# First head's score maxima taken inside the attention prologue, statistics one chunk ahead, expert bias added on VectorE

### Which function is being tuned?

```python
# layer 0: Mamba block, then attention (16 heads of 8) and 16 experts, top 2, capacity 256
x = x + _L0_attn_ref(_layernorm(x), ...)
x = x + _L0_ffn_ref(_layernorm(x), ...)
# layer 1: causal attention (16 heads of 8), then 8 experts, top 2, and a shared one
x = x + _L1_attn_ref(_layernorm(x), Wq, Wk, Wv, Wo)
x = x + _L1_ffn_ref(_layernorm(x), ...)

# attention of both layers
scores = jnp.einsum('bhqd,bhkd->bhqk', q, k)      # q, k: 16 heads, 2048 tokens, 8 wide
scores = jnp.where(causal, scores, neg)
attn = jax.nn.softmax(scores, axis=-1)
ctx = jnp.einsum('bhqk,bhkd->bhqd', attn, v)

# experts of layer 0
h = jnp.einsum('ecd,edf->ecf', xin, fc1_w) + fc1_b[:, None, :]
h = jax.nn.gelu(h, approximate=False)
eout = jnp.einsum('ecf,efd->ecd', h, fc2_w) + fc2_b[:, None, :]
eout = eout * (1.0 - MOE_TOKEN_DROPOUT)           # 0.2
moe_out = jnp.einsum('tec,ecd->td', combine, eout)
```

### What does the change do?

The 72 rows of the first head are no longer loaded. TensorE makes them from the split parts by products with 0/1 matrices (`spread_rows`), chunk by chunk, and ScalarE copies them to SBUF. As soon as a chunk's rows are there, the first head's max pieces that need no later chunk run inside the prologue, through two PSUM banks; the 15 pieces that need the last chunk stay in the ring that follows. In layer 1 VectorE takes the next chunk's statistics ahead of the split of the current one. The v products move to another PSUM bank. The experts' second bias is loaded to all partitions and added by VectorE as it copies the result out; the 0.8 goes into the gates.

```diff
+        spread_rows = sb("spread_rows", [HD, 2, 3, 9 * HD], BF16)
...
+            e.memset(spread_rows[:, :, :, :], 0.0).then_inc(consts_zeroed, 1)
+            e.wait_ge(consts_zeroed, 9)
+            blocks = spread_rows[:, :, :, :].rearrange("p w i (r j d) -> p w i r j d", r=3, d=HD)
+            for w in range(2):
+                for i in range(3):
+                    e.tensor_copy(blocks[:, 0, i, i, :, :] if w == 0 else blocks[:, 1, i, :, i, :],
+                                  ident_bf[0:HD, 0:HD].unsqueeze(1).to_broadcast([HD, 3, HD])).then_inc(consts_ready, 1)
+        SPREADS = 19
...
+        def chunk_needed(n):
+            return max(i // 4 for i, _, _, _ in MAX_PIECES[n][0])
+        BY_CHUNK = [[n for n in range(NMAX) if chunk_needed(n) == c] for c in range(NC)]
+
+        def early_work(c):
+            rows_of = [[("rows", w, r) for w in range(2)] for r in range(NC)]
+            pieces = [("max", n, c) for n in BY_CHUNK[c]]
+            return rows_of[c] + (pieces if c < NC - 2 else pieces[:4] + rows_of[NC - 1] + pieces[4:])
+        EARLY_PARTS = [early_work(c) for c in range(NC - 1)]
+        EARLY = [x for part in EARLY_PARTS for x in part]
+        FIRST_RING = ([("max", n, 1) for n in BY_CHUNK[NC - 1]] + [("max", n, 2) for n in range(2)] + [("maxrow", 0, 1)]
                       + [("max", n, 2) for n in range(2, AHEAD_MAX)])
...
+                if L == 0 and r >= 2:
+                    order.append(("early", r - 2))
                 if L == 1 and r < NC:
                     order += [("q", r), ("k", r), ("v", r)]
+                    if r > 0:
+                        order.append(("early", r - 1))
...
-            s.parts = arena[:, 14:18, :].rearrange("p a n -> p (a n)").bitcast(BF16).rearrange("p (w i n) -> p w i n", w=2, i=4)
+            s.parts = arena[:, 15:18, :].rearrange("p a n -> p (a n)").bitcast(BF16).rearrange("p (w i n) -> p w i n", w=2, i=3)
...
-            load(s.mq, s.mk, 0, 0, s.m_loaded[0])
             load(s.mq, s.mk, 1, 1, s.m_loaded[1])
+            e.wait_ge(rows_made, early_count(s.L, "rows", len(EARLY)))
             load(s.eq, s.ek, 0, 0, s.e_loaded[0])
...
+            def early_piece(x):
+
+                kind, k, c = x
+                at = EARLY.index(x)
+                if at >= 2:
+                    before = EARLY[at - 2][0]
+                    e.wait_ge(rows_made if before == "rows" else early_freed, early_count(s.L, before, at - 1))
+                if kind == "rows":
+                    e.wait_ge(s.qk_split, c + 1)
+                    e.wait_ge(consts_ready, SPREADS)
+                    for i in range(3):
+                        m = e.matmul(early_bank(at)[0:ROWS, :], spread_rows[0:HD, k, i, :], s.parts[0:HD, k, i, c * CW:(c + 1) * CW],
+                                     start=(i == 0), stop=(i == 2))
+                    m.then_inc(early_filled, 1)
+                else:
+                    e.wait_ge(rows_made, s.L * 2 * NC + 2 * (c + 1))
+                    for i, c, width, place in MAX_PIECES[k][0]:
+                        m = e.matmul(early_bank(at)[:, place:place + width], s.mq[0:ROWS, 0, i * P:(i + 1) * P],
+                                     s.mk[0:ROWS, 0, c * CW:c * CW + width], start=True, stop=True)
+                    m.then_inc(early_filled, 1)
...
+                elif what == "early":
+                    for x in EARLY_PARTS[c]:
+                        early_piece(x)
+                    continue
...
+                    if c >= 2:
+                        e.wait_ge(s.v_read, c - 1)
...
+                        e.wait_ge(x1_ready, min(c + 2, NC))
                     for t in tiles:
-                        i = e.matmul(psum_b[:, 2 * CW + t.start:2 * CW + t.stop], s.xT[:, c * CW + t.start:c * CW + t.stop], s.w[:, 2, :],
+                        i = e.matmul(psum_a[:, 2 * CW + t.start:2 * CW + t.stop], s.xT[:, c * CW + t.start:c * CW + t.stop], s.w[:, 2, :],
...
+            def first_rows(c):
+                for w, dst in enumerate((s.mq, s.mk)):
+                    e.wait_ge(early_filled, early_at(s.L, ("rows", w, c)))
+                    e.activation(dst[0:ROWS, 0, c * CW:(c + 1) * CW], early_bank(EARLY.index(("rows", w, c)))[0:ROWS, :],
+                                 ACT.Copy).then_inc(rows_made, 1)
...
+                    if r >= 2:
+                        first_rows(r - 2)
+                first_rows(NC - 1)
...
+                    if c > 0:
+                        first_rows(c - 1)
+                first_rows(NC - 1)
...
+            def early(part):
+                for x in EARLY_PARTS[part]:
+                    if x[0] == "max":
+                        at = EARLY.index(x)
+                        e.wait_ge(early_filled, early_at(s.L, x))
+                        max_read(x[1], early_bank(at), s.unread[:, at % NB, :], early_freed)
...
+                    if r >= 2:
+                        early(r - 2)
             else:
+                statistics(0)
+                scales(0)
                 for c in range(NC):
-                    statistics(c)
-                    scales(c)
+                    if c + 1 < NC:
+                        statistics(c + 1)
+                        scales(c + 1)
                     split(c)
-            dve_link(e, e.memset(s.mpart, NEG))
-            dve_link(e, e.memset(s.mparts, 0.0))
+                    if c:
+                        early(c - 1)
...
+            e.dma_start(slot(8), row_of(a["L0_ffn_fc2_b"].rearrange("e n -> (e n)"))).then_inc(moe_loaded, 16)
...
-                    e.matmul(o, ones_row[:, :], fc2_b[:, x * D:(x + 1) * D], start=True, stop=False)
                     for k in range(KF):
-                        i = e.matmul(o, h_exp[:, b, k, s * P:(s + 1) * P], fc2(x)[:, k, :], start=False, stop=(k == KF - 1))
+                        i = e.matmul(o, h_exp[:, b, k, s * P:(s + 1) * P], fc2(x)[:, k, :], start=(k == 0), stop=(k == KF - 1))
...
-                e.tensor_scalar(y_exp[:, b, :, :], psum_ab[b][:, 3 * CW:3 * CW + CAP].rearrange("p (s d) -> p s d", d=D),
-                                1.0 - 0.2, None, ALU.mult).then_inc(y_exp_ready, 1)
+                e.tensor_tensor(y_exp[:, b, :, :], psum_ab[b][:, 3 * CW:3 * CW + CAP].rearrange("p (s d) -> p s d", d=D),
+                                fc2_b[:, x:x + 1, :].to_broadcast([P, ST, D]), ALU.add).then_inc(y_exp_ready, 1)
```

More of the change, by code:

```diff
@@ L67, in program @@
         ident_bf = sb("ident_bf", [P, P], BF16)
-        ones_row = sb("ones_row", [1, P])
         ones_bf = sb("ones_bf", [P, P], BF16)
@@ L234, in constants_pool @@
             for m, v in ((ident_bf[:, :], 0.0), (mask_q[:, :], 0.0), (tri_bf[:, :], 1.0), (mask_k[:, :], 0.0), (select[:, :, :], 0.0),
-                         (sum_groups[:, :], 0.0), (ones_bf[:, :], 1.0), (ones_row[:, :], 1.0)):
+                         (sum_groups[:, :], 0.0), (ones_bf[:, :], 1.0)):
                 e.memset(m, v).then_inc(consts_zeroed, 1)
-            e.wait_ge(consts_zeroed, 9)
+            e.wait_ge(consts_zeroed, 8)
             e.affine_select(out=ident_bf[:, :], in_=ident_bf[:, :], compare_op=ALU.not_equal, fill=1.0, base=0,
@@ L673, in program, with early_count, early_at @@
         assert LEN_RING["mid"] % NB == 0
-        FIRST_RING = ([("max", n, 1) for n in range(NMAX)] + [("max", n, 2) for n in range(2)] + [("maxrow", 0, 1)]
-                      + [("max", n, 2) for n in range(2, AHEAD_MAX)])
+        def chunk_needed(n):
[8 more added lines that the diff above has]
+        FIRST_RING = ([("max", n, 1) for n in BY_CHUNK[NC - 1]] + [("max", n, 2) for n in range(2)] + [("maxrow", 0, 1)]
+                      + [("max", n, 2) for n in range(2, AHEAD_MAX)])
+        assert FIRST_RING[len(BY_CHUNK[NC - 1]) - 1] == ("max", NMAX - 1, 1)
+        early_filled, early_freed, rows_made = sem("early_filled"), sem("early_freed"), sem("rows_made")
+        def early_count(L, kind, at):
+            return sum(x[0] == kind for x in L * EARLY + EARLY[:at])
+        def early_at(L, x):
+            return L * len(EARLY) + EARLY.index(x) + 1
         AHEAD = NB
@@ L752, in attention @@
             s.order = prologue_order(L)
-            s.at = {x: n + 1 for n, x in enumerate(s.order)}
+            s.steps = [x for x in s.order if x[0] != "early"]
+            s.at = {x: n + 1 for n, x in enumerate(s.steps)}
             s.v_read = sem(f"att{L}_v_read")
             s.x, s.xn, s.xT = slot(1), x_in, slot(3)
-            s.parts = arena[:, 14:18, :].rearrange("p a n -> p (a n)").bitcast(BF16).rearrange("p (w i n) -> p w i n", w=2, i=4)
+            s.parts = arena[:, 15:18, :].rearrange("p a n -> p (a n)").bitcast(BF16).rearrange("p (w i n) -> p w i n", w=2, i=3)
             s.full = slot(4).rearrange("p (b w n) -> p b w n", b=2, w=2)
@@ L784, in tail_at @@
         def tail_at(s, what, c):
-            return len(s.order) + [x for x in TAIL if x[0] != "logits"].index((what, c)) + 1
```

(42 more changed lines are left out.)

### Where does the old version spend its time?

The page is one execution under the profiler, slowest core; times in us unless marked ns, Lnnn a source line. Parts: engine busy times, 40 slices in busy tenths (PEclk is TensorE's granted clock), DMA queues, the critical chain, the costliest instruction groups (busy, mean ns, idle before and its releaser), DMA issues.

```text
span 1819.3 us, 29106 instructions
## 1 busy us (share of the span) xinstructions
PE 1501.2 (83%) x8474; PEld 690.1 (38%) x8474; DVE 1252.2 (69%) x2830; ACT 932.1 (51%) x1835; POOL 434.4 (24%) x293
## 2 busy tenths in 40 slices
PE   6767565759999999998309724999999999879999
PEld 2222222413334433433308611234433433256665
DVE  7699999667888888881701143888888888244444
ACT  3743332234777777776303222277777777732111
POOL 5489899110110100111070160010100111000000
PEclk8888899955999999999559855599999999969999
DMA  2112122131121111110611143121121111000001
GB/s 75 38 58 81 69 70 106 34 98 41 41 54 40 40 53 40 43 37 2 187 56 47 44 84 85 27 54 42 40 53 40 43 50 41 1 18 18 18 17 32
DMA packets 67542, 91.70 MB, mean 50 GB/s; under 512 B 14041, under 2 KB 50081, under 8 KB 67457
## 3 DMA queue, kind: packets, MB, share of 16 engines
q1 hardware_dynamic: 65426, 86.66, 16.9%
q0 software_dynamic: 2048, 4.20, 1.2%
HBM read 74.50 MB, written 16.32 MB: 50 GB/s over the span
## 4 chain that ended last, share of the span: by engine, by line
PE 66%; DVE 20%; ACT 6%; POOL 3%; issue 2%; DMA 2%; SPq 1%; DVEq 0%; POOLq 0%; ACTq 0%
PE psum_a L1080 16%; PE psum_a L1061 15%; PE psum_b L1049 13%; DVE arena L581 6%; DVE arena L548 4%; PE psum_b L1777 3%; PE psum_a L1777 3%; PE psum_b L1786 2%; ACT psum_a L472 2%; PE psum_a L1786 2%; DVE extra L1341 2%; PE psum_a L1064 2%; POOL expert_inputs L1536 2%; ACT arena L1222 1%; DVE extra L1338 1%
## 5 line engine op out<-in xcount | busy, mean ns | idle before, releaser
L1222 ACT ACTIVATE arena<-psum_a 128x512 f32<-128x512 f32 (+3 forms) x1280 | 595.4, 538 | 188.4 <-PE psum_a L1064 100.8
L1341 DVE TENSOR_REDUCE extra<-psum_b 128x1 f32<-128x512 f32 x768 | 487.6, 684 | 62.0 <-PE psum_b L1049 60.4
L1049 PE MATMUL psum_b<-arena 72*128 72x512 bf16 (+3 forms) x1280 | 427.7, 372 | 33.4 <-DMA arena<-k_parts 31.7
L1061 PE MATMUL psum_a<-arena 75*128 75x512 bf16 (+3 forms) x1280 | 421.9, 357 | 3.3 <-ACT arena L1222 2.1
L1080 PE MATMUL psum_a<-arena,extra 128*32 128x512 f32 (+5 forms) x2944 | 317.5, 516 | 1.8 <-ACT arena L1222 1.4
L1338 DVE CUSTOM_DVE_ANT_0 extra<-psum_b,mask_q 128x512 bf16<-128x512 f32 (+3 forms) x512 | 224.6, 487 | 66.8 <-PE psum_b L1049 53.9
L1061 PEld LDWEIGHTS psum_a<-arena 75*128 75x128 bf16 x1280 | 119.9, 98 | 285.3 <-ACT arena L1222 205.0
L286 POOL TENSOR_TENSOR arena<-arena,extra 128x1024 f32<-128x1024 f32 x48 | 170.7, 3568 | 41.4 <-DVE arena L581 29.2
L1049 PEld LDWEIGHTS psum_b<-arena 72*128 72x128 bf16 x1280 | 119.7, 100 | 154.1 <-DMA arena<-k_parts 32.1
L964 POOL TENSOR_TENSOR arena<-arena 128x512 f32<-128x512 f32 x64 | 81.4, 1272 | 400.3 <-ACT arena L1213 269.5
L1080 PEld LDWEIGHTS psum_a<-arena,extra 128*32 128x32 f32 x2944 | 83.3, 109 | 122.9 <-ACT arena L1222 55.7
(11 more groups left out here) (307 smaller groups left out, 1684.5 us busy)
## 6 DMA issues: line engine op xcount, KB each, us to landing
arena<-q_parts SPq DMA_DIRECT2D x192, 96.0 KB
arena<-k_parts SPq DMA_DIRECT2D x192, 96.0 KB
extra<-c_rows SPq DMA_DIRECT2D x32, 512.0 KB, 3.6
arena<-in_L_ffn_fc_w_dram SPq DMA_DIRECT2D x32, 256.0 KB, 5.7
k_parts<-arena SPq DMA_DIRECT2D x40, 128.0 KB, 2.4
q_parts<-arena SPq DMA_DIRECT2D x24, 128.0 KB, 2.4
arena<-in_L_ffn_w_dram SPq DMA_DIRECT2D x24, 128.0 KB, 2.1
expert_inputs<-zeros SPq DMA_DIRECT2D x4, 512.0 KB, 6.2
```

Of the source, the lines that this page charges most:

```text
L1049: m = e.matmul(ps[:, at:at + width], s.mq[0:ROWS, b, i * P:(i + 1) * P], s.mk[0:ROWS, b, c * CW:c * CW + width], start=True, stop=True)
L1061: m = e.matmul(score_bank(p)[:, at:at + width], s.ek[0:ROWS + 3, b, j * P:(j + 1) * P], s.eq[0:ROWS + 3, b, (c + 1) * CW - width:(c + 1) * ...
L1222: m = e.activation(probabilities(s, b, kind, quad, k, width), score_bank(p)[:, at:at + width], ACT.Exp)
L1341: m = e.tensor_reduce(s.mpart[:, i, c:c + 1], ps[:, at:at + length], AX.X, ALU.max)
```

### How long did it take before?

| | |
|---|---|
| time, median of 3 runs | 1804.55 us (1804.05 to 1813.99) |
| the profiled execution | 1821.02 us, span 1819.3 us |
| TensorE, matmul | 1501.2 us busy (83%) |
| VectorE | 1252.2 us busy (69%) |
| ScalarE | 932.1 us busy (51%) |
| GpSimd | 434.4 us busy (24%) |
| layer 0's attention prologue, 326 to 377 us | TensorE 34.54, VectorE 32.68, ScalarE 22.88 us busy; granted clock 0.88 |
| 377 to 389 us | TensorE 0.55, VectorE 0.11 us busy; granted clock 0.50 |
| layer 0's experts, 950 to 1036 us | TensorE 81.91 us busy; granted clock 0.97 |
| layer 1's prologue, last three chunks, 1066 to 1116 us | TensorE 17.87, VectorE 23.24, ScalarE 15.54 us busy; granted clock 0.60 |
| 1116 to 1129 us | TensorE 0.36, VectorE 0.00 us busy; granted clock 0.50 |

### What was expected?

Three stages were taken to set the end: layer 0's experts, bound by TensorE, and both layers' attention prologues, where VectorE waits. Gains of 13 + 21 + 3 = 37 us gave 1767.5 us; predicted 1768 us, range 1756 to 1784.

### Faster or slower?

The kernel now needs 2.5% less time.

The changed kernel takes 1762.12 us (median of 4 runs, 1761.62 to 1763.95), the kernel before beside it 1808.93 us (1804.05 to 1813.99). The ratio is 0.9747, 95% interval 0.9724 to 0.977; the medians are 46.8 us apart. The profiled execution has a span of 1760.8 us against 1819.3 us.

A forecast was written before the change was run, and what follows sets the result against it.

The forecast's parts named there:

- the two large terms: Layer 0's experts, 13 us from dropped bias products, and layer 1's attention prologue, first head's last maximum 21 us earlier.
- Experts: 13 us forecast: Layer 0's experts, bound by TensorE: a bias pair occupies it 0.41 us, two pairs per expert, 16 experts, about 13 us back.
- Layer 1: 21 us forecast: Layer 1's attention prologue: rows made on chip and statistics taken ahead bring the first head's last maximum 21 us earlier.
- the wait and part of the maxima: Layer 1, after the last split: VectorE's 13.45 us standing goes, and about 11 us of maxima move forward.
- 14 us of early work: Layer 1, after the last projection: the last early part, two sets of rows and ten pieces, takes about 14 us.
- 10 us of reductions: Layer 1: twelve wide reductions of 7.26 us and three masked pieces, about 10 us together, still need the last chunk.
- Layer 0: 3 us forecast: Layer 0's attention prologue: 12.13 us wait and 21 us of maxima, but statistics not moved and pieces delaying; 3 us gained.
- about 9 us: Layer 0: the second chunk's pieces delay the last q and k by about 9 us, delaying the stores too.
- The way to the other side: Both prologues stretch 25 us each beyond the count, eating experts' and attention gains; ends at 1818 us; chance of slower 0.03.

### Why was the prediction right?

The time was forecast at 1768 us, 1756 to 1784; it is 1762.12 us. The main cause of the gain is two stages: layer 1's attention prologue, 24.5 us shorter, and layer 0's experts, 18.4 us shorter. With layer 1's prologue alone put back the kernel takes 25.2 us more (1787.33 us), with the bias products alone put back 19.2 us more (1781.34 us), with layer 0's first head alone put back 2.6 us more, within what its runs vary (1761.26 to 1768.36). Together that is 47.0 us of the measured 46.8. The direction of the two large terms was right, and all three sizes were off: two were too small by 5.4 and 3.5 us, the third too large by 3 us. That the misses offset in part is luck.

In what follows a round is the work on one chunk of 512 tokens in a prologue. It ends with the split, in which VectorE cuts the chunk's q and k into bf16 parts.

**Experts: 13 us forecast, 18.4 measured.** The step that was mis-sized is the price of a bias product. The forecast priced a pair of them at the 0.41 us by which it precedes the next product. Its price is what it does to the group: with it 1.50 us, without it 0.89 us, so 0.61 us, 32 times. It is the single row that makes it dear. With the bias put back as a product of 128 rows it costs 0.23 us in the group, and the kernel takes 1769.74 us, 7.6 us more than the changed one instead of 19.2.

The Trainium skill, page "TensorEngine Tiling (Array Packing)", Key Properties, states that changing the tiling mode, not just the tile, drains TensorE. The trace agrees as far as it goes: with products of one row between products of 128 rows, 0.38 us per pair is spent that products of 128 rows do not spend. That a product of one row changes the mode, or that the time is a drain, no run here shows.

**Layer 1: 21 us forecast, 24.5 measured.** The forecast held that the rows made on chip take the wait and part of the maxima from behind the last split, and that statistics taken ahead shorten the rounds by about as much as the early work lengthens them, and some more. The first half came in; the second was too little. Four kernels give both effects:

| layer 1, us | first statistics to first split | first to last split | last split to last maximum | sum |
|---|---|---|---|---|
| before | 9.7 | 50.5 | 38.0 | 98.2 |
| statistics ahead alone | 11.3 | 32.1 | 37.6 | 81.0 |
| rows by products alone | 9.5 | 57.2 | 23.4 | 90.1 |
| both (the changed kernel) | 11.4 | 38.5 | 23.8 | 73.7 |

(The second and third rows are the changed kernel with one part undone.) Making rows on chip takes 14.2 us from behind the last split; the forecast's 14 us of early work and 10 us of reductions still to come there make 24 us, and 23.8 were left. It puts 6 to 7 us into the rounds. Statistics ahead take 18 us from the rounds and put 1.7 us in front of the first split, where VectorE now waits for the next chunk's gathered rows. So of the 21 us forecast some 7 were left for the rounds, which gave 10.3 (12.0 less the 1.7). By the stages the larger part of layer 1's gain is the change of VectorE's order (17.2 us alone), not the rows (8.1 us alone). The times say it less clearly: without the statistics ahead the kernel takes 1779.58 us (17.5 more), without the rows 1777.09 us (15.0 more), and of the 15.0 the prologue shows only 7.3.

**Layer 0: 3 us forecast, nothing measured.** The forecast counted the wait and the maxima saved behind the last split, and against them about 9 us by which the second chunk's pieces delay the last q and k. The saving came in with 13.3 us. But the last split comes 14.3 us later against the end of the Mamba block (63.2 for 48.9 us), not 9. The last round, which holds the second chunk's pieces, adds 7.6 of them, near the 9. The other 6.7 us are there at the third split already and were put at nothing. In those rounds stand the first chunk's early work and two new waits: v moved into the bank of Mamba's last products, which now wait 4.56 and 1.53 us for VectorE to read v, where they waited for nothing before; behind the first wait the sixteen products take 3.54 us for 1.79, at a granted clock of 0.50 for 1.00. These waits are read from the trace; a kernel with the early rows and another bank for v was not tried, so how much of the 6.7 us is theirs is not shown.

**The way to the other side that was named** (two banks handing pieces over at twice the reduction's time, 25 us lost in each prologue) did not occur. Six reductions of the early work take 4.23 us, in a row of twelve in the ring that follows 7.26 us: 0.70 and 0.60 us each.

**One term was not in the sum.** 5.6 us of the difference between the traces lie in layer 1's loop, whose work the change leaves as it was; there the full clock came earlier (see the last section).

### What carries over to other kernels?

Price an instruction by the interval of the whole group with and without it, not by its own time: a bias product of one row cost half as much again as it showed (0.61 for 0.41 us a pair). Adding the bias as VectorE copies the result out cost nothing here: the copy takes 0.42 us with the addition as without, and VectorE waits about 3 us for each expert.

Before work is moved into an earlier stage, look at the order in which the engines take it. Moving VectorE's statistics ahead of a wait shortened layer 1's prologue by about twice what the moved rows did, by its stages. In layer 0, where the statistics stayed and a bank had to be shared, the same rows gave nothing. Work that is moved early is better dealt out between the products that others wait for: with the second chunk's pieces between the last q, k and v products instead of ahead of them the kernel takes 1756.08 and 1754.66 us in two sets of runs, 6.0 and 7.5 us less than the changed one.

### What had not been expected of the hardware

In both loops TensorE starts at a granted clock of 0.50 (1.2 GHz) and goes to 1.00 (2.4 GHz) only after some time, and that time differs between executions of one kernel. Layer 1's loop of one and the same kernel (the changed one with TensorE's order altered and two waits taken away) in two traces, from 10 us behind the first head's last maximum on; first the one that went up early (stretch, its length, busy time and count of TensorE, its weight loads, VectorE, ScalarE and GpSimd, granted clock, DMA share, GB/s):

```profile
1094.00:1104.00 10.00, 10.00 (x51) 4.12 (x51) 6.75 (x15) 5.30 (x13) 0.00 (x0) 0.61 0.22 44
1104.00:1114.00 10.00, 10.00 (x78) 4.14 (x76) 9.31 (x25) 8.07 (x18) 0.00 (x0) 1.00 0.01 2
```

```profile
1101.00:1111.00 10.00, 10.00 (x43) 3.94 (x46) 6.33 (x15) 5.33 (x12) 0.00 (x0) 0.50 0.16 36
1111.00:1121.00 10.00, 10.00 (x57) 3.90 (x50) 6.21 (x11) 5.16 (x11) 0.00 (x0) 0.68 0.01 2
```

The clock went up about 17 us after the maximum in the first and 26 us in the second, with TensorE busy the whole time from 1094 and 1101 us on. The loop from that maximum to its last reciprocal took 441.0 and 446.6 us. Both traces of before have 26 us and 446.6 us in layer 1, the changed kernel 18 us and 441.0 us, and the kernel before with the experts' part alone 36 us and 449.8 us, though its layer 1 is that of before. In layer 0 the two traces of before have 36 and 18 us, and 449.8 and 441.0 us. The changed kernel with layer 1's prologue wholly put back has 18 us and 441.0 us in layer 1, and the one with layer 0's first head put back has 18 us and 441.0 us there too. So these 5 to 9 us come back with no single part of the change. Whether the change as a whole plays a part is open: in layer 1's loop the clock went up late (26 to 36 us) in all three traces with both prologues as before, and in one of the eleven others. What decides when the clock goes up is open as well.

A late start of the clock is not the only loss. In the two traces shown, layer 0's loop took 443.1 and 446.7 us for 441.0, though the clock came up there after 19 us in both. Near the loop's end TensorE pauses for 1.31 us. The kernel with the same altered order and the two waits still in it has that pause too, and keeps a granted clock of 1.00 behind it. In these two traces the clock fell there, in the second to 0.50 for some 10 us. First the kernel with the two waits, then the second of the traces:

```profile
800.00:830.00 30.00, 27.57 (x203) 9.74 (x201) 8.10 (x19) 24.50 (x54) 2.54 (x2) 1.00 0.01 2
```

```profile
800.00:830.00 30.00, 28.51 (x170) 9.27 (x166) 8.29 (x20) 19.72 (x44) 1.27 (x1) 0.77 0.01 2
```

So the 21 us over which that kernel's times spread are not shown to be late starts alone.
